# A graph network of six layers: a carry closed one step later, an index copy moved, and attention nodes normalized in four parts

## What was changed

In layer 0 the two instructions that close the numerator's carry (`carry_num1`, `carry_num`) of a group, and TensorE's `outward` of it, are issued one step later, and spread between other instructions; `block_den` moves ahead of the next block's `scores`. In layer 5 the index copy (`stage`) leaves the end of the step and stands behind the next step's running maximum (`next_rows`); layer 1 keeps it where it was. In all three attention layers clip, reciprocal and multiplication of the nodes are done for each of the four parts as its gathers land, TensorE waits for the part of its chunk, and VectorE's two additions wait for one half of the products each.

```diff
--- before.py
+++ after.py
@@ -1141,11 +1141,14 @@
                 def block_sums(g, b):
                     if l == 0:
                         return
+                    if l == 1:
+                        dve.wait_ge(s_wv, a * G + g + 1)
+                        v.tensor_reduce(part[:, 0:pf], prod[:, 0:R * pf].rearrange("p (r c) -> p c r", c=pf), AX.X, ALU.add).then_inc(s_part, 1)
+                        stage(l, g + RING, b)
+
+                def next_rows(g, b):
                     dve.wait_ge(s_wv, a * G + g + 1)
-                    if l == 1:
-                        v.tensor_reduce(part[:, 0:pf], prod[:, 0:R * pf].rearrange("p (r c) -> p c r", c=pf), AX.X, ALU.add).then_inc(s_part, 1)
                     stage(l, g + RING, b)
-
 
                 def carry_max(g, u):
                     n = a * G + g + 1
@@ -1197,6 +1200,8 @@
                     later = not (isinstance(g, int) and g == 1)
                     choose(g)
                     carry_max(g - 1, 1 - u)
+                    if l == 5:
+                        next_rows(g - 1, (b - 1) % RING)
                     choose_pairs(g)
                     block_diff(g - 1, 1 - u)
                     choose_halves(g)
@@ -1220,20 +1225,24 @@
                     block_sums(g, b)
 
                 def plain_body(g, u, b, o, last=False):
+                    later = not (isinstance(g, int) and g == 1)
                     block_max(g, u)
                     carry_max(g - 1, 1 - u)
                     less_max(g, u)
+                    if later:
+                        carry_num1(g - 2, u)
                     carry_diff(g - 1, 1 - u)
+                    if later:
+                        carry_num(g - 2, u)
                     carry_clip(g - 1)
                     if not last:
                         products(g + 1, 1 - u, (b + 1) % RING, o + (b + 1) // RING)
+                    block_den(g)
+                    if not last:
                         scores(g + 1, 1 - u)
-                    block_den(g)
                     carry_den1(g - 1, 1 - u)
                     weighted(g, u, b)
                     carry_den(g - 1, 1 - u)
-                    carry_num1(g - 1, 1 - u)
-                    carry_num(g - 1, 1 - u)
 
                 if l:
                     choose(0)
@@ -1262,9 +1271,10 @@
                         plain_body(g, g % 2, g % RING, g // RING, g == G - 1)
                 else:
                     quads(dve, body, 1)
-                if l:
-                    carry_num1(G - 2, 1)
-                    carry_num(G - 2, 1)
+                if l == 5:
+                    next_rows(G - 1, (G - 1) % RING)
+                carry_num1(G - 2, 1)
+                carry_num(G - 2, 1)
                 carry_max(G - 1, 0)
                 carry_diff(G - 1, 0)
                 carry_clip(G - 1)
@@ -1279,19 +1289,24 @@
 
                 a, pf = ATT[l], PF[l]
                 w = pf + H
+                cm = comb[:, 0:NT * w].rearrange("p (t c) -> p t c", c=w)
+
+                def normalized(i):
+                    t, n = sum(PARTN[:i]), PARTN[i]
+                    dve.wait_ge(s_comb[i], 16 * n * (l + 1))
+                    d = cm[:, t:t + n, pf:w]
+                    c(v.tensor_scalar(d, d, 1e-16, None, ALU.max))
+                    c(v.reciprocal(d, d))
+                    for hh in range(H):
+                        m = pf // H
+                        v.tensor_tensor(cm[:, t:t + n, hh * m:(hh + 1) * m], cm[:, t:t + n, hh * m:(hh + 1) * m],
+                                        cm[:, t:t + n, pf + hh:pf + hh + 1].to_broadcast([P, n, m]), ALU.mult).then_inc(s_norm, 1)
+
                 for i in range(4):
-                    dve.wait_ge(s_comb[i], 16 * PARTN[i] * (l + 1))
-                cm = comb[:, 0:NT * w].rearrange("p (t c) -> p t c", c=w)
-                d = cm[:, :, pf:w]
-                c(v.tensor_scalar(d, d, 1e-16, None, ALU.max))
-                c(v.reciprocal(d, d))
-                for hh in range(H):
-                    m = pf // H
-                    v.tensor_tensor(cm[:, :, hh * m:(hh + 1) * m], cm[:, :, hh * m:(hh + 1) * m],
-                                    cm[:, :, pf + hh:pf + hh + 1].to_broadcast([P, NT, m]), ALU.mult).then_inc(s_norm, 1)
-                dve.wait_ge(s_norm, 4 * (a + 1))
-                dve.wait_ge(s_fin, a + 1)
+                    normalized(i)
+                dve.wait_ge(s_norm, 16 * (a + 1))
                 for i, (t, m) in enumerate(((0, 16), (16, NT - 16))):
+                    dve.wait_ge(s_fin, 2 * a + i + 1)
                     ps = bank[6 + i][:, 0:m * F].rearrange("p (t c) -> p t c", c=F)
                     c(v.tensor_tensor(x[:, t:t + m, :], x[:, t:t + m, :], ps, ALU.add))
                 if l == 0:
@@ -1597,9 +1612,10 @@
                     tr(bank[3][:, pf:pf + H], denS[u][:, :], ident[0:H, 0:H]).then_inc(s_back, 1)
 
                 def body(g, u):
+                    if not (isinstance(g, int) and g == 1):
+                        outward(g - 2, u)
                     rescale(g - 1)
                     inward(g, u)
-                    outward(g - 1, 1 - u)
 
                 def spread_rows(g, u):
 
@@ -1631,6 +1647,7 @@
                         body(2 * i, 0)
                         body(2 * i + 1, 1)
                     body(G - 1, 0)
+                    outward(G - 2, 1)
                     rescale(G - 1)
                     outward(G - 1, 0)
                     return
@@ -1657,7 +1674,6 @@
                 w = pf + H
                 wt = {0: w0cat, 1: wo, 5: wvocat}[l]
                 cm = comb[:, 0:NT * w].rearrange("p (t c) -> p t c", c=w)
-                pe.wait_ge(s_norm, 4 * (a + 1))
                 pe.wait_ge(s_w, 16 * (NW + 5))
 
                 def products(i):
@@ -1666,14 +1682,16 @@
                     for k in range(m):
                         n = t + k
                         last = mm(bank[6 + n // 16][:, (n % 16) * F:(n % 16 + 1) * F], aT[i % 2][0:pf, k * P:(k + 1) * P], wt[:, :], start=True, stop=True)
-                    return last
+                    if i in (3, NCH - 1):
+                        last.then_inc(s_fin, 1)
                 for i, (t, m) in enumerate(CH):
+                    pe.wait_ge(s_norm, 16 * a + 4 * (PART[i] + 1))
                     for k in range(m):
                         last = tr(bank[4 + i % 2][0:pf, k * P:(k + 1) * P], cm[:, t + k, 0:pf], ident[:, :])
                     last.then_inc(s_aT, 1)
                     if i:
                         products(i - 1)
-                products(NCH - 1).then_inc(s_fin, 1)
+                products(NCH - 1)
 
             def convolution(l):
                 q = CONV[l]
```

## What the kernel has to compute

```python
s = jnp.einsum('hef,hef->eh', Q[:, receiver], K[:, sender]) * scale
m = jax.ops.segment_max(s, receiver, num_segments=n)
e = jnp.exp(s - m[receiver])
denom = jax.ops.segment_sum(e, receiver, num_segments=n)
num = jax.ops.segment_sum(e[..., None] * Vs, receiver, num_segments=n)
attn = jnp.where(denom[..., None] > 0, num / denom_safe[..., None], 0.0)
return x + attn.mean(axis=1) @ Wout
```

## The kernel as it stood

| | before |
|---|---|
| median of three runs | 7974.75 us (7973.12 to 7974.83) |
| the profiled execution's own time | 7978.21 us |
| its span | 7976.5 us |
| mean granted TensorE clock | 0.791 of full speed |
| VectorE (DVE) busy | 5976.7 us, 75% |
| TensorE (PE) busy | 6347.2 us, 80% |
| GpSimd (POOL) busy | 5225.1 us, 66% |
| ScalarE (ACT) busy | 3452.4 us, 43% |
| chain that ended last, by engine | POOL 25%, PE 24%, DVE 22%, issue 21%, DMA 4% |

### One profiled run, no edit

The page is one execution under the profiler, slowest core; times in us unless marked ns, Lnnn a source line. Parts: engine busy times, 40 slices in busy tenths (PEclk is TensorE's granted clock), DMA queues, the critical chain, the costliest instruction groups (busy, mean ns, idle before and its releaser), DMA issues.

```text
span 7976.5 us, 235225 instructions
## 1 busy us (share of the span) xinstructions
PE 6347.2 (80%) x80590; PEld 5462.1 (68%) x80590; DVE 5976.7 (75%) x21048; ACT 3452.4 (43%) x7642; POOL 5225.1 (66%) x5432
## 2 busy tenths in 40 slices
PE   3666766666776886888868999799998999788886
PEld 2666655656665665555547998699887989577775
DVE  9666665555555997887777888688877888599996
ACT  0222222222222332666644555455554555466664
POOL 1777777777775222777766777577766777477775
PEclk9555555565555886999979999899998999788887
DMA  1100002000001222222211111111111111122221
GB/s 56 62 2 2 2 2 35 16 16 16 16 16 38 49 48 59 39 39 39 39 29 29 29 29 29 24 30 29 29 26 28 29 29 29 38 38 39 39 39 35
DMA packets 492182, 242.78 MB, mean 30 GB/s; under 512 B 267378, under 2 KB 476392, under 8 KB 489255
## 3 DMA queue, kind: packets, MB, share of 16 engines
q1 hardware_dynamic: 318928, 149.99, 8.5%
q0 software_dynamic: 173184, 91.94, 8.0%
HBM read 170.73 MB, written 70.71 MB: 30 GB/s over the span
## 4 chain that ended last, share of the span: by engine, by line
POOL 25%; PE 24%; DVE 22%; issue 21%; DMA 4%; DVEq 2%; ACT 1%; POOLq 0%; SPq 0%; ACTq 0%
PE bank L1714 16%; POOL rows L652 8%; POOL d_sorted L627 8%; POOL d_slots L627 7%; DVE comb L1321 4%; DMA d_sorted<-row_st,pos_st 3%; DVE conv L1138 2%; PE bank L1579 2%; DVE comb L1345 2%; DVE sc_ L1098 2%; PE bank L1692 2%; DVE window L1362 2%; POOL comb L662 2%; PE bank L1704 1%; DVE runmax L1155 1%
## 5 line engine op out<-in xcount | busy, mean ns | idle before, releaser
L652 POOL DMA_INDIRECT rows<-d_tab,idx_st x3321 | 3189.0, 960 | 1338.4 <-issue 928.4
L1943 ACT ACTIVATE conv<-bank 128x512 f32<-128x512 f32 x1476 | 1396.0, 1102 | 731.7 <-PE bank L1692 722.7
L1714 PE MATMUL bank<-comb 128*128 128x160 bf16 x16740 | 1234.2, 234 | 98.7 <-DVE comb L1345 66.8
L1714 PEld LDWEIGHTS bank<-comb 128*128 128x128 bf16 x16740 | 1160.8, 98 | 148.4 <-DVE comb L1345 96.9
L627 POOL DMA_INDIRECT d_sorted<-row_st,pos_st x984 | 943.4, 959 | 322.4 <-issue 288.2
L627 POOL DMA_INDIRECT d_slots<-pay_st,pos_st x784 | 758.4, 967 | 251.4 <-issue 250.8
L1506 PE MATMUL bank<-conv 128*128 128x25 f32 x3536 | 853.9, 368 | 0.0
L1506 PEld LDWEIGHTS bank<-conv 128*128 128x128 f32 x3536 | 816.5, 301 | 0.0
L1321 DVE TENSOR_SCALAR comb<-comb,colid 128x384 bf16<-128x384 f16 x1860 | 506.3, 335 | 375.6 <-PE bank L1714 369.2
L1692 PE MATMUL bank<-fill,conv 32*128 32x64 f32 x23616 | 743.1, 273 | 0.0
L1613 PE MATMUL bank<-comb,conv 128*128 128x320 bf16 x3720 | 599.4, 326 | 159.6 <-ACT conv L1860 158.1
(11 more groups left out here) (332 smaller groups left out, 12752.8 us busy)
## 6 DMA issues: line engine op xcount, KB each, us to landing
rows<-d_tab,idx_st POOLq DMA_INDIRECT x3321
comb<-d_lo SPq DMA_DIRECT2D x372, 96.0 KB
d_sorted<-comb SPq DMA_DIRECT2D x16, 1107.0 KB
rows<-d_sorted SPq DMA_DIRECT2D x123, 144.0 KB, 2.2
d_blk<-conv SPq DMA_DIRECT2D x246, 66.0 KB
comb<-d_lo_a SPq DMA_DIRECT2D x248, 64.0 KB
d_sorted<-row_st,pos_st POOLq DMA_INDIRECT x984, 2.1
d_slots<-pay_st,pos_st POOLq DMA_INDIRECT x784, 2.1
```

Source lines behind the costliest of these rows:

```text
L652: pool.indirect_dma_start(out=rows[b][:, r * f:(r + 1) * f], out_offset=None, in_=D[f"tab{l}"], in_offset=bass.IndirectOffsetOnAxis(ap=idx ...
L1714: last = mm(spread_x[:, j, :, :], oh[:, k, j * P:(j + 1) * P], xparts[:, part, :, :].rearrange("p (a k) f -> p k a f", k=LO)[:, k, :, :], ...
L1943: last = cp(view[:, i, :, :, :], bank[4 + i][:, :].rearrange("p (j b k) -> p j b k", j=R, k=16), ACT.Copy)
```

## On the chip

The edit saved 0.66% of the run time.

The changed kernel takes 7919.42 us, the median of four runs (7915.68 to 7922.58), against 7973.93 us for the kernel before beside it (7968.98 to 7974.83): 54.5 us less, a ratio of 0.9934 with a 95% interval from 0.9921 to 0.9946. The forecast was 7912 us, with a range from 7880 to 7938 us.

A forecast was written before the change was run, and what follows sets the result against it. VectorE was taken to pace layer 0's loop, GpSimd's gathers layer 5's, and normalization with TensorE's chunks to follow the last gather at the nodes. Independent terms 17 + 13 + 33 = 63 us gave 7912 us, between 7880 and 7938 us.

The forecast's parts named there:

- Nodes, forecast 33 us: Nodes of the three attention layers: normalizing in four parts hides work under the gathers; 8 + 12 + 13 = 33 us.
- the first two parts and their chunks hide under the gathers: Attention nodes: of 20.7 us from clip to addition, about three chunks and part of a normalization stay, some 8 us.
- Layer 0's loop, forecast 17 us: Layer 0's loop: shorter VectorE steps could give 25 us over 122 steps, counted as 17 us because TensorE is nearly full.
- two such pairs, numerator and clip, give back about 0.2 us a step: Layer 0's loop, VectorE: instructions that need nothing of the one before start sooner, about 0.2 us a step.
- The product's waits for its weights: Layer 0's loop: in slow steps the numerator product waits 0.26 us for TensorE's weights, and this wait goes.
- Layer 5's loop, forecast 13 us: Layer 5's loop: the wait for the index copy and a shorter tail behind the last gather are won, 13 us.
- the gathers set the floor: Layer 5's loop: GpSimd's gathers run almost without a break, 682 in 859 us, and limit what a shorter VectorE step wins.
- 12.2 us was spent waiting for the index copy: Layer 5's loop: the gathers' only waiting, 12.2 us in 859 us, was for the index copy and can be won.
- 0.3 us a step: Layer 5's loop: taking the index copy from behind the long product shortens VectorE's step by perhaps 0.3 us.
- The way to a slower kernel: Layer 5's loop: gathers wait 0.6 us a step for the later copy, 73 us against 50, 7998 us; slower 0.02.

## Looking back

### Why the prediction was right, and where its sizes were off

The forecast was 7912 us; measured were 7919.42 us against 7973.93 us before, 54.5 us less. The main cause is the nodes of the attention layers, normalized and multiplied in four parts while their gathers still run. With that alone put back to one part the kernel took 7955.26 us, beside a kernel before of 7978.85 us, so it is worth 31 to 36 us of the 54.5 us; in the traces the stretches around the nodes shrank by 36.6 us.

**Nodes, forecast 33 us.** The prediction said that the first two parts and their chunks hide under the gathers and about three chunks stay, some 8 us. So they do: the time from clip to first addition was 20.7 us, with the clip 2.6 us after the last gather's start, and in the changed kernel 9.6 us lie between the third part's clip and the last addition, with that clip 1.2 us after the last gather's start. The spans around the nodes shrank by 9.6, 12.6 and 14.4 us in layers 0, 1 and 5, against 8, 12 and 13 us forecast.

**Layer 0's loop, forecast 17 us.** It gave 15.7 us, and lost them again when the carry alone was put back (546.7 us against 531.5 us). The size was right for partly wrong reasons. The step that failed is "two such pairs, numerator and clip, give back about 0.2 us a step": the undisturbed step fell from 4.28 to 4.21 us only. The clip waits on a semaphore for the numerator's scan of two blocks back. In the old order that scan started 1.5 us ahead of the clip, with five instructions between them; in the new one it is the instruction just ahead, so the clip starts 0.55 us behind it where an instruction whose waits are long met starts 0.38 to 0.40 us behind a scan. One dependent pair was taken apart and another put together. With the scan moved three instructions ahead of the clip the undisturbed step is 4.14 us. The undisturbed step gives 8.5 us over the loop (122 times 0.07 us). The rest comes mostly from something that the forecast had no term for, and so from luck: VectorE's loop of four steps turns 29 times, and in the old order each turn came right behind the numerator's product and scan and made the clip wait (29 waits, 5.6 us). The steps with a turn took 4.66 us and the others 4.42 us; in the new order, where the turn falls under the 1.20 us weighted product, they take 4.34 and 4.36 us. The 0.24 us between them, 29 times, is 7 us. With the carry alone put back the clip's 29 waits were back too. The product's waits for its weights, which the forecast counted as won (31 waits, 10.0 us), did go, but the block's maximum now waits for TensorE instead (36 waits, 12.0 us).

**Layer 5's loop, forecast 13 us.** It gave 8.2 us. That the gathers set the floor was right for the kernel after: its products wait for rows 107 times, 48.3 us in all, and with five gathers in place of six the loop falls from 927.0 to 878.3 us. For the kernel before it was wrong. There, with the index copy behind the long product, VectorE's own step was 7.65 us, and taking a gather away changed nothing (933.5 against 934.3 us). With five gathers, the move of the copy took 0.45 us off VectorE's step, 55 us over the loop, 13 us of it at the loop's 29 turns; with six, the gathers, at 7.6 us a step, hid all but 8 us. The forecast had 0.3 us a step for it. The term "12.2 us was spent waiting for the index copy" was a misreading: 40 pauses of 0.305 us are the ordinary distance between two gathers, with the copy's name on them because its semaphore came last. The gathers never paused for longer. What was won is the trail of VectorE behind the last gather, 20.8 us before and 6.6 us after, less 6.4 us that the gathers themselves took longer.

**The way to a slower kernel** was that gathers would wait 0.6 us a step for the later copy. They didn't: none of the 737 distances between gathers held a pause over 0.35 us in any kernel with six gathers. Only with five gathers a step, where VectorE sets the pace, did they wait for the copy, 1.2 us at a time.

### What to carry to other kernels

Work that waits for the last of many transfers can often start on the first of them: cut it into the parts that the transfers already count, and only the last parts stay on the path. When an instruction is moved away from the one it depends on, look at who depends on the moved one, as a wait that was always met can become the new bubble. Put the longest instruction of an unrolled loop at its end: here each turn behind short ones cost 0.25 to 0.5 us, and under a product of 1.20 us nothing. A step that two engines set almost equally (7.65 and 7.56 us here) gives back only the small difference, whatever is taken off one of them; and a pause with a releaser's name is a wait only where it is longer than the pauses without one.

### What the runs showed of the hardware

**A wait behind a scan.** On VectorE an instruction whose waits are long met starts 0.38 to 0.40 us after a scan of 0.45 to 0.48 us, before the scan's end; one that waits for the scan starts 0.55 to 0.56 us after it, behind its end.

**The turn of a loop.** The branch of a loop of VectorE takes 0.05 to 0.06 us itself, but the first selection of layer 5 behind it started 0.42 to 0.50 us late where a copy of 0.17 us was the last instruction ahead of the turn, 29 times each in the kernel before and in both kernels with the copy put back. In layer 0, with a scan of 0.48 us ahead of it, the undisturbed step grew from 4.28 to 4.56 us. With the weighted product of 1.20 us running at the branch, neither loss is there.

**TensorE's clock in layer 0.** The loop of the changed kernel ran with a granted clock of 0.85, changing between 1.2 and 2.4 GHz, and TensorE was busy for 89 of 100 us. With the scan moved ahead it ran at 1.00, 2.4 GHz, and was busy for 80 of 100 us, while it did more matmuls (536 against 508). The loop was 24.3 us shorter (531.5 and 507.2 us), of which the undisturbed step's 0.07 us makes 8.5 us; the other 16 us are what the slow steps cost the changed kernel. In them TensorE's transposes at the lower clock held VectorE up (0.35 us in the row of the changed kernel); whether the shorter VectorE step keeps the clock up, or something else in the new order does, no run here settles.

**Gathers that take longer.** The 738 gathers of layer 5 were busy for 711.4 to 712.3 us in the four kernels with the copy moved, and for 705.3 and 705.7 us in the two with the copy behind the product. In the changed kernel, from 6955 to 7815 us, some 9 us of that fell on the 102 gathers that started 6.0 to 6.5 us behind the weighted product, 0.09 us longer on average, as VectorE and GpSimd ran in lockstep there. The Trainium skill, page "SBUF — State Buffer", section "Who interferes with whom", says that GpSimd and VectorE share a port pair that some of VectorE's copies and tensor-scalar operations take whole. A tensor-scalar operation (line 998) overlaps many of the long gathers in the changed kernel, but it can't be the cause by itself: in the kernel before, the 120 gathers that overlap it took 0.955 us on average and the others 0.956 us. No experiment took an operation out, so the cause stays open.
